# Self attention in one core's kernel: values projected between keys and queries

## The chip, the cores and the metric

The kernel runs on one core of a Trainium2 chip. The metric is the device time of one execution in microseconds; of several runs the median is given. Engines are named TensorE (PE in the profile, with its weight loads as PEld), VectorE (DVE), ScalarE (ACT), GpSimd (POOL) and SyncE (SP).

## What is computed

The program is a two-layer network on 64 sequences of 32 tokens with 256 features: cross attention to a context, self attention, a mixture of experts, and the same three kinds again. Only the first self attention is touched by the change:

```python
kqv = jnp.einsum('bse,fe->bsf', x, W_kqv)
k, q, v = jnp.split(kqv, 3, axis=-1)          # 16 heads of 16 features
...
score = jnp.einsum('bhqd,bhkd->bhqk', q, k) / scale + bias[None]
score = jnp.where(causal[None, None], score, -jnp.inf)
attn = jax.nn.softmax(score, axis=-1)
out = jnp.einsum('bhqk,bhkd->bhqd', attn, v)
```

It is called as `x = x + _L0_attn_ref(_layernorm(x, axis=-1), L0_attn_W_kqv)`. All arithmetic is in fp32.

## The kernel before

The 2048 tokens stand as 16 tiles of 128 rows (`TILES`), each tile four sequences (`BPT`) of 32 tokens. `XT` holds the normalised tokens turned round, features on the partitions. The stage lies between two barriers of all engines, so no other stage overlaps it. Each engine has its own program, written out without a loop on the device; semaphores in the table `S` order them.

For one tile t TensorE does six things:

- *keys* (L962): 4 matmuls into `ps_k`; VectorE's `mask` (L1085, two operations) writes them into `k_own`, each head in its own columns
- *queries* (L970): 4 matmuls into the first half of `ps_qv`; ScalarE's `take_q` (L1044) copies them to `q_t`
- *values* (L979): 32 small matmuls into the second half of the same `ps_qv`; ScalarE's `take_v` (L1058, four copies) brings them to `v_own`
- *scores* (L1016): 16 matmuls into `ps_s`, from `q_t` and `k_own`
- *turning* (L991): 4 transposes of the normalised probabilities; `take_turned` (L1050) copies them on ScalarE
- *attending* (L1003): 16 matmuls of turned probabilities and values into `ps_o`; VectorE's `add` (L1116) adds them to `X`

Each fp32 matmul stands in the trace as two records, each transpose as one.

Between scores and turning lies the softmax: VectorE adds the bias (L1098), takes the maximum (L1100) and subtracts it (L1102) in `shift`; ScalarE takes the exponential (L1038); VectorE's `normalise` sums (L1106), inverts (L1108) and multiplies (L1112).

The engines work on different tiles at one time. In round j, TensorE's order is: project keys and queries of tile j+3, turn tile j, attend tile j-1, project the values of tile j+3, score tile j+3. VectorE's is: shift tile j+2, normalise tile j, mask tile j+3, add tile j-1. ScalarE's is: exponential of tile j+2, `take_q` of j+3, `take_turned` of j, `take_v` of j+3. The first three rounds have no turning, the last four no projection. What is not yet ready at the head of an engine's program holds all behind it.

`project_values` begins with a wait for the copy of the same tile's queries:

```python
def project_values(t):
    pe.wait_ge(S["q_copied"], t + 1)
```

`score` waits for the masked keys, the copied queries and the bias added to the tile before (which frees `ps_s`). `ps_k`, `ps_qv`, `q_t` and `k_own` have two buffers each, `v_own` five, `ps_s`, `ps_t` and `ps_o` one.

Of the kernel before, what the change touches and what calls it, by code (L numbers as in the profile page):

```python
# [20 lines left out]
BATCH, SEQ, D = 64, 32, 256  # L21
CTX = 257
TOKENS = BATCH * SEQ
P = 128
TILES = TOKENS // P
BPT = P // SEQ
KT = D // P
# [878 lines left out]
def self_attention(nc, A, X, XT, ident):  # L906
# [7 lines left out]
    with Space(nc, "self") as sp:  # L914
        w = sp.sb("w", [P, KT, 3 * D])
# [10 lines left out]
        ps_qv = [sp.ps(f"ps_qv{s}", [P, 2, D]) for s in range(2)]  # L926
# [6 lines left out]
        S = {n: sp.sem(n) for n in names}  # L933

        with sp.block() as block:

            @block.sync
            def _(sync):
                sync.dma_start(w[:, :, :], A["L0_attn_w"]).then_inc(S["loaded"], 16)
                for r in range(2):  # L940
                    part = slice(r * HALF_ROWS, (r + 1) * HALF_ROWS)
                    sync.dma_start(own[part, :], A["own16"][part, r * RUN:(r + 1) * RUN]).then_inc(S["own_loaded"], 16)
                for b in range(BPT):
                    sync.dma_start(bias[b * SEQ:(b + 1) * SEQ, :, :].rearrange("q (g h) k -> q g h k", h=RUN),
                                   A["alibi"].rearrange("(h q) g k -> q g h k", q=SEQ)).then_inc(S["bias_loaded"], 16)
# [6 lines left out]
            @block.tensor  # L952
            def _(pe):
                pe.wait_ge(S["loaded"], 16)

                def project(t):
                    cols = slice(t * P, (t + 1) * P)
                    if t >= 2:
                        pe.wait_ge(S["k_masked"], KT * (t - 1))
                    for m in range(KT):  # L960
                        for c in range(KT):
                            last = nc.tensor.matmul(ps_k[t % 2][:, m * P:(m + 1) * P], w[:, c, m * P:(m + 1) * P],  # L962
                                                    XT[:, c, cols], start=(c == 0), stop=(c == KT - 1))
                    last.then_inc(S["k_made"], 1)
                    if t >= 2:
                        pe.wait_ge(S["q_copied"], t - 1)
                        pe.wait_ge(S["v_copied"], t - 1)
                    for m in range(KT):
                        for c in range(KT):
                            last = nc.tensor.matmul(ps_qv[t % 2][:, 0, m * P:(m + 1) * P], w[:, c, D + m * P:D + (m + 1) * P],  # L970
                                                    XT[:, c, cols], start=(c == 0), stop=(c == KT - 1))
                    last.then_inc(S["q_made"], 1)

                def project_values(t):
                    pe.wait_ge(S["q_copied"], t + 1)
                    for b in range(BPT):
                        for h in range(RUN):
                            for c in range(KT):
                                last = nc.tensor.matmul(  # L979
                                    ps_qv[t % 2][h * SEQ:(h + 1) * SEQ, 1, b * GROUPS * HD:(b + 1) * GROUPS * HD],  # L980
                                    XT[:, c, t * P + b * SEQ:t * P + (b + 1) * SEQ],
                                    w[:, c, 2 * D:3 * D].rearrange("p (g h d) -> p h g d", g=GROUPS, h=RUN)[:, h, :, :],
                                    start=(c == 0), stop=(c == KT - 1))
                    last.then_inc(S["v_made"], 1)

                def turn(t):
                    pe.wait_ge(S["normed"], t + 1)
                    if t >= 1:
                        pe.wait_ge(S["t_copied"], t)
                    for g in range(GROUPS):  # L990
                        last = nc.tensor.transpose(ps_t[:, g, :],  # L991
                                                   probs[t % 2][:, g * RUN:(g + 1) * RUN, :].rearrange("p h k -> p (h k)"), ident[:, :])
                    last.then_inc(S["turned"], 1)

                def attend(t):
                    pe.wait_ge(S["t_copied"], t + 1)
                    pe.wait_ge(S["v_copied"], t + 1)
                    if t >= 1:
                        pe.wait_ge(S["added"], t)
                    for g in range(GROUPS):  # L1000
                        for b in range(BPT):
                            rows = slice(b * SEQ, (b + 1) * SEQ)
                            last = nc.tensor.matmul(ps_o[rows, g * RUN * HD:(g + 1) * RUN * HD], probs_t[t % 2][:, g, rows],  # L1003
                                                    v_own[t % VB][:, b, g, :, :].rearrange("p h d -> p (h d)"), start=True, stop=True)
                    last.then_inc(S["attended"], 1)

                def score(t):
                    pe.wait_ge(S["k_masked"], KT * (t + 1))
                    pe.wait_ge(S["q_copied"], t + 1)
                    if t >= 1:  # L1010
                        pe.wait_ge(S["biased"], t)
                    for c in range(KT):
                        for b in range(BPT):
                            for r in range(2):
                                part = slice(r * HALF_ROWS, (r + 1) * HALF_ROWS)
                                last = nc.tensor.matmul(  # L1016
                                    ps_s[b * SEQ:(b + 1) * SEQ, r, c * P:(c + 1) * P],
                                    q_t[t % 2][part, c, b * SEQ:(b + 1) * SEQ],
                                    k_own[t % 2][part, c, b, :, :].rearrange("p h k -> p (h k)"), start=True, stop=True)
                    last.then_inc(S["scored"], 1)  # L1020

                for j in range(-3, TILES + 1):
                    if j + 3 < TILES:
                        project(j + 3)
                    if 0 <= j < TILES:
                        turn(j)
                    if 1 <= j:
                        attend(j - 1)
                    if j + 3 < TILES:
                        project_values(j + 3)  # L1030
                    if j + 3 < TILES:
                        score(j + 3)

# [1884 lines left out]
```

## Time and profile before

| | us |
|---|---|
| median of 3 runs | 3395.26 (3394.12 to 3400.7) |
| the profiled execution | 3402.02 |
| its span on the core | 3400.2 |
| self attention, first matmul to last addition | 625.4 to 755.8 |
| TensorE busy over the span | 2862.3 (84%) |
| VectorE busy over the span | 2053.6 (60%) |
| ScalarE busy over the span | 1683.2 (50%) |
| mean granted TensorE clock, share of full speed | 0.926 |

The self attention is about 4% of the span, so its rows are read in its own stretch of the timeline. Times are from the start of the span. In a timeline row the first number is the start, the second how long the merged group lasted; what stands in brackets is how long the engine had been idle before it and what released it ("issue": nothing that the profile shows).

### The profile page before, as it was taken

The page shows a single profiled execution, that of the slowest core. Times are in us where ns is not written, and L with a number is a line of the kernel's source. Part 1 is how long each engine was busy: PE and PEld are TensorE (multiplying, and loading weights), DVE is VectorE, ACT ScalarE, POOL GpSimd, SP SyncE. Part 2 cuts the span into 40 slices and gives each one's busy share as a digit, 9 for nine tenths or more (in the row PEclk, how much of TensorE's full clock was granted, in tenths as well). Part 3 has the DMA queues.
Part 4 walks back from the last instruction along what each step waited for, and adds up shares of the span by engine and source line. Part 5 has one row for each costly group of instructions (what it writes and reads, how often), then busy time and mean ns, then how long its engine had stood idle before and what let it go on. Part 6 is the DMA issues. An engine that isn't in the chain of part 4 may idle for free. (4 is left out here: it accounts for less than half of the span.)

```text
span 3400.2 us, 63093 instructions
## 1 busy us (share of the span) xinstructions
PE 2862.3 (84%) x20167; PEld 2297.8 (68%) x20167; DVE 2053.6 (60%) x4200; ACT 1683.2 (50%) x3874; POOL 1259.9 (37%) x1245
## 2 busy tenths in 40 slices
PE   5999998653399999489999999997768968887998
PEld 4888887542266666377778787886357727766887
DVE  3676765665533333367777777764288658855776
ACT  3666665330122222166666666674466547643332
POOL 2333434002233333344444444431077517730110
PEclk8999999885699999789999999999889979997999
DMA  1111110001266666412121212110000000000001
GB/s 56 34 34 31 34 31 19 14 2 40 91 197 201 194 202 197 146 46 62 50 62 50 62 50 62 50 51 32 1 1 1 1 0 1 1 1 24 24 23 34
DMA packets 114933, 187.87 MB, mean 55 GB/s; under 512 B 21298, under 2 KB 75892, under 8 KB 114180
## 3 DMA queue, kind: packets, MB, share of 16 engines
q1 hardware_dynamic: 95474, 129.27, 12.1%
q0 software_dynamic: 15360, 48.25, 5.1%
q10 hardware_dynamic: 3986, 8.83, 0.7%
q8 instruction: 71, 1.16, 0.1%
q14 instruction: 42, 0.34, 0.0%
HBM read 147.53 MB, written 38.70 MB: 55 GB/s over the span
## 5 line engine op out<-in xcount | busy, mean ns | idle before, releaser
L2638 POOL TENSOR_TENSOR mamba_scan_inp<-mamba_dtu,mamba_scan_b_all 128x512 f32<-128x512 f32 x256 | 320.0, 1274 | 105.1 <-ACT mamba_scan_b_all L2655 50.7
L2763 DVE TENSOR_TENSOR_SCAN mamba_scan_h<-mamba_scan_dec,mamba_scan_inp 128x512 f32<-128x512 f32 x256 | 298.2, 1208 | 30.5 <-ACT mamba_scan_dec L2662 27.7
L711 POOL DMA_INDIRECT chosen_rows<-table,top_slots x192 | 181.7, 946 | 285.0 <-DVE chosen_y L821 235.0
L1871 PE MATMUL cross_ps_s<-cross_kv_t,cross_q_keys 128*128 128x290 f32 x1536 | 255.2, 308 | 20.1 <-ACT cross_kv_t L2053 15.6
L1871 PEld LDWEIGHTS cross_ps_s<-cross_kv_t,cross_q_keys 128*128 128x128 f32 x1536 | 223.6, 192 | 52.0 <-issue 22.2
L1318 POOL TENSOR_TENSOR cross_in_probs<-cross_in_probs,cross_in_row 128x514 f32<-128x514 f32 x128 | 133.6, 1044 | 316.6 <-DVE cross_in_row L1533 316.6
L2077 ACT ACTIVATE cross_probs<-cross_ps_s,cross_row 128x289 f32<-128x289 f32 x256 | 128.5, 502 | 189.9 <-DVE cross_row L2272 189.8
L1905 PE MATMUL cross_ps_z<-cross_probs_t,cross_kv 128*128 128x512 f32 x768 | 219.4, 407 | 1.1
L2662 ACT ACTIVATE mamba_scan_dec<-mamba_dt,mamba_decay 128x496 f32<-128x496 f32 x256 | 173.2, 679 | 80.9 <-DVE mamba_scan_h L2763 80.9
L361 PE MATMUL moe_experts_pair<-moe_experts_x,moe_experts_wgu 128*128 128x512 f32 x816 | 199.6, 394 | 15.7 <-POOL moe_experts_wd L337 15.7
L821 DVE TENSOR_SCALAR chosen_y<-chosen_ps_y,chosen_rows 128x256 f32<-128x256 f32 x192 | 81.2, 478 | 208.8 <-PE chosen_ps_y L751 208.8
L2708 PE MATMUL mamba_scan_ps_y<-ident,mamba_scan_weighed 128*128 128x128 f32 x1536 | 196.6, 279 | 0.0
L2703 PE MATMUL mamba_scan_ps_t<-ident,mamba_scan_h 128*128 128x128 f32 x1024 | 156.1, 287 | 40.7 <-ACT mamba_scan_weighed L2670 30.3
L751 PE MATMUL chosen_ps_y<-chosen_wd,chosen_hidden 128*128 128x256 f32 x768 | 181.3, 386 | 5.7 <-DVE chosen_hidden L831 1.4
L2708 PEld LDWEIGHTS mamba_scan_ps_y<-ident,mamba_scan_weighed 128*128 128x128 f32 x1536 | 186.0, 196 | 0.0
L751 PEld LDWEIGHTS chosen_ps_y<-chosen_wd,chosen_hidden 128*128 128x128 f32 x768 | 140.6, 190 | 60.0 <-issue 43.5
L361 PEld LDWEIGHTS moe_experts_pair<-moe_experts_x,moe_experts_wgu 128*128 128x128 f32 x816 | 150.3, 190 | 44.4 <-POOL moe_experts_wd L337 15.8
L785 ACT COPY chosen_x_t<-chosen_ps_x 128x384 f32<-128x384 f32 x128 | 55.1, 482 | 241.9 <-PE chosen_ps_x L735 241.9
L1459 ACT ACTIVATE cross_in_probs<-cross_in_ps_s,cross_in_row 128x257 f32<-128x257 f32 x256 | 119.3, 472 | 111.0 <-DVE cross_in_row L1528 111.0
L2703 PEld LDWEIGHTS mamba_scan_ps_t<-ident,mamba_scan_h 128*128 128x128 f32 x1024 | 116.5, 145 | 78.3 <-ACT mamba_scan_weighed L2670 45.7
L1905 PEld LDWEIGHTS cross_ps_z<-cross_probs_t,cross_kv 128*128 128x128 f32 x768 | 136.8, 189 | 28.3 <-DVE cross_probs_t L2263 7.7
L2272 DVE TENSOR_REDUCE cross_row<-cross_ps_s 128x1 f32<-128x289 f32 x256 | 114.7, 449 | 68.1 <-PE cross_ps_s L1871 68.0
(333 smaller groups left out, 7013.6 us busy)
## 6 DMA issues: line engine op xcount, KB each, us to landing
chosen_wgu<-in_L_ffn_up SPq DMA_DIRECT2D x64, 384.0 KB, 3.7
y_rows<-chosen_y SPq DMA_DIRECT2D x64, 384.0 KB, 2.5
cross_in_ctx_t<-in_ctx_t SPq DMA_DIRECT2D x64, 257.0 KB, 2.7
cross_raw<-in_ctx SPq DMA_DIRECT2D x64, 256.0 KB, 2.8
cross_kv_tail<-tail_parts SPq DMA_DIRECT2D x64, 99.0 KB
chosen_wd<-in_L_ffn_down SPq DMA_DIRECT2D x64, 96.0 KB
tail_parts<-cross_latent_parts SPq DMA_DIRECT2D x48, 128.0 KB
moe_experts_wgu<-in_L_ffn_up SPq DMA_DIRECT2D x17, 256.0 KB, 2.6
```

The costliest lines, as they stand in the source:

```text
L361: last = nc.tensor.matmul(pair[n % 2][:, half, :], wgu_parts[s][a][:, k, col:col + FP], x[b][:, k, q * NB:(q + 1) * NB], start=(k == 0 and ...
L711: nc.gpsimd.indirect_dma_start(rows[e % 4][:, r, :], None, table[:, :], bass.IndirectOffsetOnAxis(ap=slots[:, e, r:r + 1], axis=0)).then_i ...
L751: last = nc.tensor.matmul(ps_y[:, r, :], hidden[s % 2][:, j, r * P:(r + 1) * P], wd[s][:, j, :], start=(j == 0), stop=(j == 1))
L1318: nc.gpsimd.tensor_tensor(probs[s][:, 2 * r:2 * r + 2, :], probs[s][:, 2 * r:2 * r + 2, :], row[s][:, 2, 2 * r:2 * r + 2].rearrange("p (g ...
L1871: last = nc.tensor.matmul(ps_s[:, g % 2, 0:COLS], q_keys[a][:, c, s4, g * P:(g + 1) * P], kv_t[s2][b][:, c, :], start=(c == 0 and a + b == 0),
L1905: nc.tensor.matmul(ps_z[:, c, :], kv_parts[s4 % 2][a][:, n, c * P:(c + 1) * P], probs_t[b][:, n, :], start=(n == 0 and a + b == 0), stop=F ...
L2077: nc.scalar.activation(probs[s2][:, g, 0:KEYS], ps_s[:, g % 2, 0:KEYS], ACT.Exp, bias=row[s2][:, 0, g:g + 1], accum_out=row[s2][:, 1, g:g ...
L2638: nc.gpsimd.tensor_tensor(inp[c][:, :], dtu[:, c, q * NQ:(q + 1) * NQ], b_all[s][:, :], ALU.mult).then_inc(fed, 1)
L2662: nc.scalar.activation(dec[c % 2][:, :].rearrange("p (b s) -> p b s", s=SEQ)[:, :, 1:], steps[:, :, 1:], ACT.Exp, scale=decay[:, c, bass.d ...
L2703: last = nc.tensor.transpose(ps_t[b % 2][:, c * P:(c + 1) * P], h[s][c][:, b * P:(b + 1) * P], ident[:, :])
L2708: last = nc.tensor.matmul(ps_y[:, b, c * P:(c + 1) * P], weighed[b][:, c * P:(c + 1) * P], ident[:, :], start=False, stop=False, skip_grou ...
L2763: v.tensor_tensor_scan(h[s][c][:, :], dec[c % 2][:, :], inp[c][:, :], 0.0, ALU.mult, ALU.add).then_inc(scanned, 1)
```

## The change

The values' matmuls move into `project`, ahead of the queries' matmuls; the function `project_values`, its call and its wait for `q_copied` go. The waits that stood ahead of the queries (queries and values of tile t-2 copied) now stand ahead of the values.

```diff
                     if t >= 2:
                         pe.wait_ge(S["q_copied"], t - 1)
                         pe.wait_ge(S["v_copied"], t - 1)
-                    for m in range(KT):
-                        for c in range(KT):
-                            last = nc.tensor.matmul(ps_qv[t % 2][:, 0, m * P:(m + 1) * P], w[:, c, D + m * P:D + (m + 1) * P],
-                                                    XT[:, c, cols], start=(c == 0), stop=(c == KT - 1))
-                    last.then_inc(S["q_made"], 1)
-
-                def project_values(t):
-                    pe.wait_ge(S["q_copied"], t + 1)
                     for b in range(BPT):
                         for h in range(RUN):
                             for c in range(KT):
...
                                     start=(c == 0), stop=(c == KT - 1))
                     last.then_inc(S["v_made"], 1)
+                    for m in range(KT):
+                        for c in range(KT):
+                            last = nc.tensor.matmul(ps_qv[t % 2][:, 0, m * P:(m + 1) * P], w[:, c, D + m * P:D + (m + 1) * P],
+                                                    XT[:, c, cols], start=(c == 0), stop=(c == KT - 1))
+                    last.then_inc(S["q_made"], 1)
...
                     if 1 <= j:
                         attend(j - 1)
-                    if j + 3 < TILES:
-                        project_values(j + 3)
                     if j + 3 < TILES:
                         score(j + 3)
```

The first place is TensorE in one round with all six parts, from j = 1 on. Before, one round reads (keys, queries, turning, attending, values, scores):

```order
L962 MATMUL self_ps_k<-XT,self_w 128x128 x4
L970 MATMUL self_ps_qv<-XT,self_w 128x128 x4
L991 MATMUL self_ps_t<-ident,self_probs 128x128 x4
L1003 MATMUL self_ps_o<-self_v_own,self_probs_t 32x64 x16
L979 MATMUL self_ps_qv<-self_w,XT 32x64 x32
L1016 MATMUL self_ps_s<-self_k_own,self_q_t 32x128 x16
```

The values (32x64 x32) stand between attending and scores. In the changed kernel, where lines below the diff have other numbers, the same round on TensorE reads:

```order
L962 MATMUL self_ps_k<-XT,self_w 128x128 x4
L971 MATMUL self_ps_qv<-self_w,XT 32x64 x32
L979 MATMUL self_ps_qv<-XT,self_w 128x128 x4
L988 MATMUL self_ps_t<-ident,self_probs 128x128 x4
L1000 MATMUL self_ps_o<-self_v_own,self_probs_t 32x64 x16
L1013 MATMUL self_ps_s<-self_k_own,self_q_t 32x128 x16
```

The 32 values' matmuls have moved ahead of the queries, and scores follow attending.

The second place is TensorE at tile 1, in the rounds before the first turning, with its waits. The semaphores carry the names of an earlier stage that used the same numbers: cross0_in_ctx_loaded0 is `q_copied`, cross0_in_loaded is `k_masked`, cross0_in_end_copied is `biased`. Before:

```order
L962 MATMUL self_ps_k<-XT,self_w 128x128 x4
L970 MATMUL self_ps_qv<-XT,self_w 128x128 x4
L979 MATMUL self_ps_qv<-self_w,XT 32x64 [waits cross0_in_ctx_loaded0]
L979 MATMUL self_ps_qv<-self_w,XT 32x64 x31
L1016 MATMUL self_ps_s<-self_k_own,self_q_t 32x128 [waits cross0_in_end_copied,cross0_in_ctx_loaded0,cross0_in_loaded]
L1016 MATMUL self_ps_s<-self_k_own,self_q_t 32x128 x15
```

The first of the values' matmuls waits for the queries' copy. In the changed kernel, the same tile on TensorE:

```order
L962 MATMUL self_ps_k<-XT,self_w 128x128 x4
L971 MATMUL self_ps_qv<-self_w,XT 32x64 x32
L979 MATMUL self_ps_qv<-XT,self_w 128x128 x4
L1013 MATMUL self_ps_s<-self_k_own,self_q_t 32x128 [waits cross0_in_end_copied,cross0_in_ctx_loaded0,cross0_in_loaded]
L1013 MATMUL self_ps_s<-self_k_own,self_q_t 32x128 x15
```

That wait is gone; the scores' wait for the same copy stays. On the other engines the order of instructions is the same in both kernels.

## Rows read from the trace of the kernel before

**Rows 1.** Merged timeline of TensorE's matmuls, one undisturbed tile.
```profile
682.61 0.66 PE L991 MATMUL self_ps_t<-ident,self_probs 128*128 128x128 f32 x4 [2.00 <-DVE self_probs L1112]
683.20 0.65 PE L1003 MATMUL self_ps_o<-self_v_own,self_probs_t 128*32 128x64 f32 x32
683.67 1.15 PE L979 MATMUL self_ps_qv<-self_w,XT 128*32 128x64 f32 x64
684.75 0.67 PE L1016 MATMUL self_ps_s<-self_k_own,self_q_t 64*32 64x128 f32 x32
685.35 1.16 PE L962 MATMUL self_ps_k<-XT,self_w 128*128 128x128 f32 x8
686.34 1.06 PE L970 MATMUL self_ps_qv<-XT,self_w 128*128 128x128 f32 x8
689.40 0.66 PE L991 MATMUL self_ps_t<-ident,self_probs 128*128 128x128 f32 x4 [2.00 <-DVE self_probs L1112]
```

**Rows 2.** The same timeline, VectorE in the same tile: mask, addition, bias, probabilities.
```profile
682.48 1.28 DVE L1085 TENSOR_TENSOR self_k_own<-self_ps_k,self_own 128x512 f32<-128x512 f32 x2
683.92 0.42 DVE L1116 TENSOR_TENSOR X<-X,self_ps_o 128x256 f32<-128x256 f32 x1 [0.16 <-PE self_ps_o L1003]
685.52 0.69 DVE L1098 TENSOR_TENSOR self_soft<-self_ps_s,self_bias 128x512 f32<-128x512 f32 x1 [1.18 <-PE self_ps_s L1016]
...
688.65 0.69 DVE L1112 TENSOR_TENSOR self_probs<-self_shifted,self_row 128x512 f32<-128x512 f32 x1
```

**Rows 3.** The same timeline, a weight load after a change of tile shape.
```profile
685.34 0.97 PEld L962 LDWEIGHTS self_ps_k<-XT,self_w 128*128 128x128 f32 x8 [0.20 <-issue]
```

**Rows 4.** The same timeline, ScalarE: exponential and the queries' copy.
```profile
687.70 0.63 ACT L1038 ACTIVATE self_shifted<-self_shifted 128x512 f32<-128x512 f32 x1 [1.31 <-DVE self_shifted L1102]
...
688.35 0.37 ACT L1044 COPY self_q_t<-self_ps_qv 128x256 f32<-128x256 f32 x1
```

**Rows 5.** Merged timeline, the first four tiles on VectorE, TensorE and ScalarE.
```profile
631.83 1.16 PE L962 MATMUL self_ps_k<-XT,self_w 128*128 128x128 f32 x8
...
632.01 0.69 DVE L1098 TENSOR_TENSOR self_soft<-self_ps_s,self_bias 128x512 f32<-128x512 f32 x1 [3.09 <-PE self_ps_s L1016]
...
634.06 1.28 DVE L1085 TENSOR_TENSOR self_k_own<-self_ps_k,self_own 128x512 f32<-128x512 f32 x2
...
634.87 0.37 ACT L1044 COPY self_q_t<-self_ps_qv 128x256 f32<-128x256 f32 x1
...
635.29 1.17 PE L979 MATMUL self_ps_qv<-self_w,XT 128*32 128x64 f32 x64 [1.41 <-ACT self_q_t L1044]
...
637.17 0.69 DVE L1098 TENSOR_TENSOR self_soft<-self_ps_s,self_bias 128x512 f32<-128x512 f32 x1 [1.82 <-PE self_ps_s L1016]
...
642.29 0.69 DVE L1098 TENSOR_TENSOR self_soft<-self_ps_s,self_bias 128x512 f32<-128x512 f32 x1 [1.79 <-PE self_ps_s L1016]
...
645.96 1.28 DVE L1085 TENSOR_TENSOR self_k_own<-self_ps_k,self_own 128x512 f32<-128x512 f32 x2
...
648.55 0.69 DVE L1098 TENSOR_TENSOR self_soft<-self_ps_s,self_bias 128x512 f32<-128x512 f32 x1 [1.32 <-PE self_ps_s L1016]
```

**Rows 6.** Timeline of VectorE, the bias of the last tile.
```profile
738.86 0.69 DVE L1098 TENSOR_TENSOR self_soft<-self_ps_s,self_bias 128x512 f32<-128x512 f32 x1 [2.66 <-PE self_ps_s L1016]
```

**Rows 7.** Timeline of TensorE, idle times without a releaser: shortest, longest, last.
```profile
693.00 0.44 PE L1016 MATMUL self_ps_s<-self_k_own,self_q_t 64*32 64x128 f32 x11 [0.84 <-issue]
...
701.06 0.22 PE L979 MATMUL self_ps_qv<-self_w,XT 128*32 128x64 f32 x1 [1.49 <-issue]
...
738.32 0.45 PE L1016 MATMUL self_ps_s<-self_k_own,self_q_t 64*32 64x128 f32 x15 [1.20 <-issue]
```

**Rows 8.** Busy time by stretch, ahead of and in two falls of clock.
```profile
core 0: us, PE busy (x) PEld busy (x) DVE busy (x) ACT busy (x) POOL busy (x), PEclk, DMA share, GB/s
657.00:661.00 4.00, 2.02 (x18) 1.83 (x18) 3.79 (x7) 1.00 (x2) 0.00 (x0) 1.00 0.02 4
661.50:664.50 3.00, 3.00 (x113) 2.83 (x116) 0.82 (x2) 0.79 (x2) 0.00 (x0) 0.50 0.02 5
...
716.00:719.00 3.00, 1.41 (x13) 1.22 (x11) 2.79 (x6) 1.38 (x4) 0.00 (x0) 1.00 0.00 0
719.50:722.50 3.00, 3.00 (x82) 2.67 (x85) 1.48 (x3) 0.58 (x1) 0.00 (x0) 0.50 0.02 5
```

**Rows 9.** DMA queues between 600 and 760 us: packets, MB, share of 16 engines.
```profile
q8 instruction: 19, 0.31, 0.9%
```

## Prediction

> **What bounds the kernel now.** I read the page first: one span of 3400.2 us on one core, TensorE busy for 84% of it. The self attention stage is only some 130 us of that, so every gain here is small against the whole, and I went straight to the merged timeline of the stage, TensorE first, then VectorE and ScalarE.
>
> An undisturbed tile repeats every 6.79 us. Taking TensorE's turning at 682.61 as zero: attending starts at +0.59, values at +1.06, scores at +2.14 and end at +2.81; then keys at +2.74 and queries at +3.73 to +4.79, and then TensorE stands still for 2.00 us until the next turning at +6.79, released by VectorE's probabilities [rows 1]. VectorE starts the softmax of the next tile (adding the bias) at 685.52, 0.10 us after the scores end, having idled 1.18 us for them; its softmax and normalising operations run without a gap to 689.34, and 0.06 us later TensorE turns [rows 1, 2]. So the two engines hand one loop back and forth: VectorE 3.82 us, TensorE turning, attending, values and scores 2.81 us, and the two hand-overs of 0.10 and 0.06. Values are 1.08 us of that loop, while TensorE's wait of 2.00 us is inside it too. That wait is the place to look at.
>
> **What the change moves.** Values leave the serial part between turning and scores and go between keys and queries, into the time when VectorE works and TensorE waits. Nothing is added or removed but one wait: values no longer wait for the queries' copy. VectorE, ScalarE and the DMA queues keep their order.
>
> *The steady tile.* Without the values, the scores could start at +1.06, but they also need VectorE's masked keys: the second mask ends at 682.48 + 1.28 = 683.76, +1.15, and with the hand-over of 0.06 the scores start at +1.21 [rows 1, 2]. They last 0.67 and end at +1.88; the bias follows 0.10 later at +1.98, where it was +2.91. VectorE's own queue does not stop it: the addition to X starts at +1.31 and ends at +1.73 [rows 2]. The saving is 0.93 us, not the 1.08 us that values take, and the period becomes 5.86 us. VectorE then idles 0.25 us per tile where it idled 1.18; it is nearly the bound.
>
> *Does the moved work fit?* Keys start 0.60 after the scores, at +1.81; values 0.99 later at +2.80; they take 1.08; queries run from +3.88 for 1.06 to +4.94 [rows 1]. The next turning is at +5.86: 0.92 us to spare. Going from one tile shape of the array to the next costs weight loading 0.20 us of idle time between scores and keys [rows 3]; the new order has two such changes more, keys to values and values to queries, so 0.40 at that row's price, and 0.52 is still spare. Lower bound of this price nothing, and up to 0.46 each it is covered. I count it at nothing.
>
> *The queries' copy, now later.* ScalarE's exponential starts 2.18 us after the bias, so at +4.16, and lasts 0.63 [rows 2, 4]. The queries are there at +4.94; the copy of 0.37 us ends by +5.4. The scores that need it start at 5.86 + 1.21 = +7.07, so 1.7 us to spare. Behind the copy in ScalarE's queue stands the copy of the turned probabilities, which cannot start before +5.86 anyway. The copies of the values come straight after that one instead of waiting for TensorE; nobody waits for them before the attending of their tile, three tiles later.
>
> *The first tiles.* There, values wait for the queries' copy, which stands behind the exponential: at 635.29 after 1.41 us [rows 5]. Tile 1 in the new order: keys at 631.83 as now, values +0.99, queries +1.08 more, ending 1.06 later at 634.96; copy to about 635.39, scores at 635.44, bias 0.77 later at 636.21 instead of 637.17: 0.96 saved. Tile 2, counted from tile 1's bias: queries end at 2.96, exponential over at 2.74, copy to 3.39, scores 3.44 and bias 4.21, where the rows have 642.29 - 637.17 = 5.12: 0.91 saved. Tile 3 has a turning and no attending: second mask at 645.96 + 1.28 = 647.24, bias 0.83 later at 648.07 instead of 648.55: 0.48 saved. Tile 0 does the same work in a different order, copy exposed in both: nothing. The last tiles have no projections: nothing.
>
> *Undisturbed sum:* 0.96 + 0.91 + 0.48 + 12 x 0.93 = 13.5 us.
>
> *The disturbed tiles.* From the bias of tile 3 at 648.55 to that of tile 15 at 738.86 are 12 periods and 90.3 us [rows 5, 6]; twelve of 6.79 would be 81.5. The 8.8 us of difference have two causes. In four tiles TensorE stands without any releaser at the end of the values or inside the scores, 0.84 to 1.49 us each; the shortest, the longest and the last stand in [rows 7]. In two the granted clock falls from 1.00 to 0.50, that is from 2.4 to 1.2 GHz, for about 3 us just as turning, attending and values run; ahead of both falls TensorE was busy for about half the time (2.02 of 4.00 us, 1.41 of 3.00) [rows 8].
>
> For the stalls my reading, not shown by these rows, is instruction supply: 19 instruction transfers of 16 KB fall on the stage [rows 9], and the stalls come at the end of the run in which TensorE goes through its instructions fastest, attending, values and scores, 128 matmul records in 2.2 us. The new order cuts that run in two: attending and scores with 64 records, then keys, 8 records in 0.99 us, then the 64 of the values. A stall that moves into keys, values or queries has 0.92 us of cover and shows at most 1.49 - 0.92 = 0.57. For the clock: TensorE's idle time per tile goes from 2.00 in 6.79 us to about 1.07 in 5.86 (0.92 and the 0.15 before the scores), so it should fall less often. Bounds: nothing left of the 8.8, or all of it, or beyond it a fully exposed 1.49 in each of 12 tiles, 17.9. I take 1.5 left: one fall of the clock or three stalls that stick out by half a microsecond, nearer to the lower end since the shape of both causes changes.
>
> The Trainium skill ("Runtime: NRT & Kernel Launch", section on instruction fetch mechanics) says that the sequencer fetches the next 16 KiB page while it executes the current one, and that the crossing is mostly hidden. If the stalls are such crossings, the trace disagrees, since 1.49 us are open in rows 7. By the page none would be left in the new order and the saving would be near the 22.3 us of the lower bound; the rows alone allow that and less.
>
> **Sum.** 13.5 + 8.8 - 1.5 = 20.8 us. The profiled execution took 3402.0 us (span 3400.2), so 3381.2 for its like. The median of the three timed runs, 3395.3, is 6.8 lower, and the saving is the same there: 3374.5, rounded to 3375.
>
> **Rivals.**
> *The disturbances stay as large.* Only the undisturbed sum is gained, 13.5: 3381.8. For it: both causes are outside this kernel's order of waits, and I know the stalls' cause by inference only. Against: both sit in the 2.00 us gap or right behind it, and the change alters that. With half of them left, 3377.
>
> *The supply of instructions becomes the bound.* The same records go through in 5.86 instead of 7.5 us, and a stall within attending or scores has no cover. One of 1.49 in each of 12 tiles costs 17.9; the saving shrinks to 13.5 + 8.8 - 17.9 = 4.4, so 3390.9, no change that can be measured. Against it: four stalls in 12 tiles now, and the wait for the probabilities, directly ahead of attending, still gives supply time to catch up.
>
> *Changing the array's shape costs far more than the row says; slower.* Values now have a change of shape on both sides. Two changes per tile have to eat the spare 0.92, the saving of 0.93 and the disturbances' 8.8 / 12 = 0.73 before the kernel gets slower, so it decides from 2.58 / 2 = 1.29 us each. At 1.6 each, 0.62 a tile over 13 tiles, 8 us: 3403. Against it: the nearest row has 0.20, six times less. The Trainium skill ("TensorEngine Tiling (Array Packing)", section Tiling Modes) speaks for this rival in kind: a change of tiling mode drains TensorE, while moving among the tiles of one mode does not. The trace agrees in kind, with the 0.20 of rows 3 as the size.
>
> *The change does not act:* scores might wait for the later queries' copy instead. That takes 1.7 us more than worked out, and I put it into the no-change case.
>
> **How the numbers follow.** Forecast 0.74, with an own range of 3368 to 3380; disturbances unchanged 0.17 (3378 to 3386); supply as the bound or no effect 0.06; slower through changes of shape 0.03. A measurement of this kernel can tell about 0.2%, 6.8 us, from no change: below 3388.5 is faster. The first two cases lie there, 0.91; same 0.06; slower 0.03. The range from 3367 to 3386 holds the first two and takes in half the spread of the three runs, 3.3 us, on either side of the forecast and of the first rival's centre.
>
> **What would show it.** Right: in an undisturbed tile the turnings are 5.86 us apart, TensorE's wait for the probabilities is about 0.5 to 0.9 instead of 2.00, scores start 0.06 after the second mask, and VectorE's wait for scores is about 0.25. In the first tiles the waits of the values for the queries' copy are gone. From tile 3's bias to tile 15's there are 70 to 73 us instead of 90.3. Wrong: scores released by ScalarE's query copy; TensorE without a wait before turning; long gaps between keys, values and queries; stalls without a releaser in attending or scores of most tiles; or a granted clock at half for longer than before. If the stage shortens as said and the time does not, the loss is in later stages, whose instructions are the same.

## The result

The changed kernel takes 3382.65 us (median of six runs, 3377.04 to 3385.17) where the kernel before, timed beside it, takes 3396.53 (3393.53 to 3400.7). The ratio is 0.995 with a 95% interval of 0.9939 to 0.996, that is 13.6 to 20.7 us less, 17.0 in the middle; the two medians themselves lie 13.9 apart. 3375 was forecast, 7.7 us too fast. The measured time lies inside the range that was stated for the whole, 3367 to 3386, but outside the 3368 to 3380 put on the forecast itself; it falls among the 3378 to 3386 put on the rival of unchanged disturbances.

The profiled execution of the changed kernel has a span of 3375.3 us, with the same number of instructions as before:

```profile
span 3375.3 us, 63093 instructions
...
PE 2855.8 (85%) x20167; PEld 2290.8 (68%) x20167; DVE 2053.5 (61%) x4200; ACT 1682.8 (50%) x3874; POOL 1262.0 (37%) x1245
```

The stage itself came out nearly as worked out. The merged timeline of the changed kernel, one tile, TensorE with one row of its weight loads, VectorE and ScalarE in order of time (start, length, and in brackets the idle time before and its releaser); these rows answer to [rows 1, 2, 4]:

```profile
663.92 1.28 DVE L1080 TENSOR_TENSOR self_k_own<-self_ps_k,self_own 128x512 f32<-128x512 f32 x2
...
664.05 0.42 PEld L988 LDWEIGHTS self_ps_t<-ident,self_probs 128*128 128x128 f32 x4 [0.89 <-DVE self_probs L1107]
664.05 0.66 PE L988 MATMUL self_ps_t<-ident,self_probs 128*128 128x128 f32 x4 [0.70 <-DVE self_probs L1107]
...
664.64 0.65 PE L1000 MATMUL self_ps_o<-self_v_own,self_probs_t 128*32 128x64 f32 x32
...
665.25 0.67 PE L1013 MATMUL self_ps_s<-self_k_own,self_q_t 64*32 64x128 f32 x32
665.36 0.42 DVE L1111 TENSOR_TENSOR X<-X,self_ps_o 128x256 f32<-128x256 f32 x1 [0.16 <-PE self_ps_o L1000]
...
665.85 1.16 PE L962 MATMUL self_ps_k<-XT,self_w 128*128 128x128 f32 x8
666.03 0.69 DVE L1093 TENSOR_TENSOR self_soft<-self_ps_s,self_bias 128x512 f32<-128x512 f32 x1 [0.25 <-PE self_ps_s L1013]
...
666.94 1.17 PE L971 MATMUL self_ps_qv<-self_w,XT 128*32 128x64 f32 x64
...
668.04 1.16 PE L979 MATMUL self_ps_qv<-XT,self_w 128*128 128x128 f32 x8
...
669.24 0.37 ACT L1039 COPY self_q_t<-self_ps_qv 128x256 f32<-128x256 f32 x1 [0.41 <-PE self_ps_qv L979]
...
669.90 0.66 PE L988 MATMUL self_ps_t<-ident,self_probs 128*128 128x128 f32 x4 [0.70 <-DVE self_probs L1107]
```

From turning to turning, the period of a tile, 5.85 us pass (669.90 - 664.05); 5.86 was worked out, and 6.79 it was. Scores start 0.05 after the second mask ends (663.92 + 1.28 = 665.20) and 0.61 after attending starts, VectorE waits 0.25 us for scores where it waited 1.18, and the values stand in the gap: TensorE's wait ahead of turning is 0.70 instead of 2.00.

From tile 3's bias to tile 15's (the stretch, from here on) 70.08 us pass (642.72 to 712.80) instead of 90.3 [rows 5, 6]; twelve undisturbed periods of 5.85 would be 70.2. Of the disturbed tiles nothing is left on the path. The granted clock stays at full speed throughout that stretch, and one idle time without a releaser is left, inside the values, covered. Busy time by stretch (PE, PEld, DVE, ACT, POOL, then granted clock, DMA share, GB/s), which answers to [rows 8], and TensorE's timeline, which answers to [rows 7]:

```profile
643.00:711.00 68.00, 60.41 (x1709) 49.91 (x1708) 61.09 (x106) 33.69 (x81) 0.00 (x0) 1.00 0.01 4
```

```profile
697.29 0.64 PE L971 MATMUL self_ps_qv<-self_w,XT 128*32 128x64 f32 x22 [0.22 <-issue]
```

The first tiles gained less than forecast. Tile 1's scores and the rows that lead to them, which answer to [rows 5]:

```profile
627.64 1.16 PE L962 MATMUL self_ps_k<-XT,self_w 128*128 128x128 f32 x8
627.81 0.69 DVE L1093 TENSOR_TENSOR self_soft<-self_ps_s,self_bias 128x512 f32<-128x512 f32 x1 [3.49 <-PE self_ps_s L1013]
...
628.73 1.17 PE L971 MATMUL self_ps_qv<-self_w,XT 128*32 128x64 f32 x64
...
629.84 1.16 PE L979 MATMUL self_ps_qv<-XT,self_w 128*128 128x128 f32 x8
...
629.87 1.28 DVE L1080 TENSOR_TENSOR self_k_own<-self_ps_k,self_own 128x512 f32<-128x512 f32 x2
...
631.03 0.37 ACT L1039 COPY self_q_t<-self_ps_qv 128x256 f32<-128x256 f32 x1 [0.42 <-PE self_ps_qv L979]
...
631.50 0.67 PE L1013 MATMUL self_ps_s<-self_k_own,self_q_t 64*32 64x128 f32 x32 [0.51 <-DVE self_k_own L1080]
```

Keys, values and queries take 3.36 us from 627.64 to 631.00 where the sum had 3.13. The scores go 0.10 after the queries' copy ends (631.40); the profile names the second mask, but that was done at 631.15 (629.87 + 1.28). Tile 0's bias to tile 3's takes 14.91 us instead of 16.54: 1.63 saved, not 2.35.

So the stage, from its first matmul to its last addition's start, is 108.4 us instead of 129.9, 21.5 less, while the timed runs lost some 14 to 17. Where the rest is was the first question for the experiments.

### The profile page after: what moved, and what is told of

Same layout as the page of the kernel before. It is cut to its first block and busy times, and to the rows that moved or that the text cites. A ratio compares the mean times of both kernels' runs of the same rounds, so it can differ in the third digit from the quotient of the medians.

```text
span 3375.3 us, 63093 instructions
## 1 busy us (share of the span) xinstructions
PE 2855.8 (85%) x20167; PEld 2290.8 (68%) x20167; DVE 2053.5 (61%) x4200; ACT 1682.8 (50%) x3874; POOL 1262.0 (37%) x1245
## 3 DMA queue, kind: packets, MB, share of 16 engines
q8 instruction: 71, 1.16, 0.1%
```

## Experiments

**Is the profile of before an ordinary one?** The kernel before, with no edit, was profiled three times more, and the changed kernel once more, with five more timed runs.

> The kernel before, unchanged, profiled a second time: it asks how much of the 21.9 us that the stage lost between the two profiles belongs to this one profile of before. Theory (the four idle times without a releaser come from the supply of instructions, the two falls of the clock from TensorE's idle time): the idle times stand in the same rounds of the stage again, 3.5 to 5 us in all, the falls of the clock may stand elsewhere or be more or fewer; from tile 3's bias to tile 15's 87 to 93 us. Rival (both are chance): idle times in other rounds, and the stretch anywhere between 81.5 (undisturbed) and 95.

> The kernel before, profiled a third time. The timed runs lost some 16 to 17 us where 20.8 were forecast; the stage, from its first matmul to its last addition, lost 21.5 us against the first profile of before and 17.1 against the second. Theory (the first profile caught an execution with more falls of the clock and longer idle times than usual, so the term for the disturbed tiles was taken too large): from tile 3's bias to tile 15's 84 to 88 us, the stage 123 to 127 us. Rival (90 us is usual, and the changed kernel loses some 4 us in a later stage): 89 to 92 us and a stage of 129 to 131 us.

> The kernel before, profiled a fourth time, for the same question: by the theory the mean of the four profiles from tile 3's bias to tile 15's is 86 to 88 us, by the rival 89 or more.

> The changed kernel, unchanged, profiled again and timed in five more rounds. Theory: the stage is as before, 70.1 us from tile 3's bias to tile 15's within 0.5, and what the runs differ by (3377 to 3385) lies in other stages; ratio to before 0.994 to 0.996. Rival (the good profile was a lucky one): the stretch is 3 us or more longer, with idle times or falls of the clock in it.

| profile | tile 3's bias to tile 15's | stage | falls of the clock among these tiles |
|---|---|---|---|
| before, first | 90.31 | 129.90 | 2 |
| before, second | 86.03 | 125.75 | 1 |
| before, third | 85.60 | 125.23 | 1 |
| before, fourth | 89.93 | 129.56 | 2 |
| changed, first | 70.08 | 108.44 | 0 |
| changed, second | 70.09 | 108.67 | 0 |

The four of before have a mean of 87.97 us, just within the 86 to 88 of the theory, with two executions near 90 and two near 86 (the second, at 86.03, is below the 87 to 93 that was expected of it); the disturbed tiles' share over 81.5 is 6.5 us in the mean, not 8.8. The stage's mean is 127.6, and the changed kernel's 108.6, so 19.1 us go on average. The idle times without a releaser come back in the same rounds: 6, 7 and 12 in all four, 1 in two. In the second profile the three exposed ones make 2.72 us, where 3.5 to 5 were expected. TensorE's timeline in the second profile of before, the same three places with 11, 1 and 15 records after them as in [rows 7]:

```profile
688.64 0.44 PE L1016 MATMUL self_ps_s<-self_k_own,self_q_t 64*32 64x128 f32 x11 [1.12 <-issue]
...
696.70 0.27 PE L979 MATMUL self_ps_qv<-self_w,XT 128*32 128x64 f32 x1 [0.68 <-issue]
...
732.53 0.45 PE L1016 MATMUL self_ps_s<-self_k_own,self_q_t 64*32 64x128 f32 x15 [0.92 <-issue]
```

Their places are fixed by the program, their length is not. The falls of the clock move about. In the second profile of before one lies round the idle time that ends at 696.70; busy time by stretch ahead of it, in it and after it:

```profile
644.00:694.00 50.00, 34.44 (x1036) 29.48 (x1040) 37.77 (x65) 21.58 (x50) 0.00 (x0) 1.00 0.01 2
694.50:697.50 3.00, 2.32 (x83) 1.90 (x81) 0.27 (x1) 0.48 (x2) 0.00 (x0) 0.50 0.00 0
697.50:732.00 34.50, 24.35 (x749) 20.64 (x732) 26.17 (x45) 15.47 (x37) 0.00 (x0) 1.00 0.01 3
```

The five new runs of the changed kernel have a median of 3377.92 us, the runs of before beside them 3394.84, ratio 0.9952 (0.9939 to 0.9966): 16.3 us less. The rest of the program does not take the gain back: from the last addition to the end of the span there are 2644.4, 2648.9, 2642.3 and 2644.9 us in the four profiles of before (mean 2645.1), and 2645.6 in both of the changed kernel. The rival with a loss in a later stage falls. The 19.1 of the profiles lies inside both intervals. The four profiled executions of before took 3398.8 us in the mean, 2 to 4 us above the medians of its timed runs (3396.5 and 3394.8), so they may hold more disturbance than an ordinary execution; no run shows it, since only profiled executions have a trace.

**Does the place among the projections matter?** Values behind the queries, with their wait for the copy kept:

```diff
                     if j + 3 < TILES:
                         project(j + 3)
+                        project_values(j + 3)
...
-                    if j + 3 < TILES:
-                        project_values(j + 3)
                     if j + 3 < TILES:
                         score(j + 3)
```

> Values also in the gap, but behind the queries and with their wait for the queries' copy: keys, queries, values, turning. Theory (values must not stand behind ScalarE's copy, which stands behind the exponential): counted from the bias, the exponential ends at 2.81, the copy at 3.20, values run from 3.25 to 4.33, so the turning comes at about 4.40 instead of 3.87; the period is about 6.4 us, from tile 3's bias to tile 15's 76 to 77 us, and tiles 1 and 2 gain nothing over before; some 8 us slower than the changed kernel and some 13 faster than before. Rival (the gap is enough, the order in it does not matter): 70.1 us and the time of the changed kernel.

3383.68 us, ratio 0.9969 (0.9959 to 0.9978); 5.8 us slower than the changed kernel beside it, which has 3377.92. The period is 6.30 us and the stretch 75.6. The merged timeline, from the exponential to the scores:

```profile
674.74 0.63 ACT L1037 ACTIVATE self_shifted<-self_shifted 128x512 f32<-128x512 f32 x1 [1.42 <-DVE self_shifted L1101]
...
675.39 0.37 ACT L1043 COPY self_q_t<-self_ps_qv 128x256 f32<-128x256 f32 x1
...
675.69 0.69 DVE L1111 TENSOR_TENSOR self_probs<-self_shifted,self_row 128x512 f32<-128x512 f32 x1
...
675.82 1.17 PE L979 MATMUL self_ps_qv<-self_w,XT 128*32 128x64 f32 x64 [1.38 <-ACT self_q_t L1043]
676.30 1.28 DVE L1084 TENSOR_TENSOR self_k_own<-self_ps_k,self_own 128x512 f32<-128x512 f32 x2
...
676.92 0.66 PE L991 MATMUL self_ps_t<-ident,self_probs 128*128 128x128 f32 x4
...
677.50 0.65 PE L1003 MATMUL self_ps_o<-self_v_own,self_probs_t 128*32 128x64 f32 x32
...
678.09 0.67 PE L1016 MATMUL self_ps_s<-self_k_own,self_q_t 64*32 64x128 f32 x32
```

The queries' copy goes when ScalarE's exponential is over, although the queries are long made; TensorE waits 1.38 us for it, and with the values behind it the turning comes 0.54 after the probabilities (675.69 + 0.69 = 676.38). So the gap alone is not what pays: the place in the gap brings the period from 6.79 to 6.30 us, the removed wait the rest to 5.85. The theory holds to 0.1 us in the period; the stretch is 0.4 below the 76 to 77 expected, the loss against the changed kernel 5.8 us where some 8 were.

The same rows bear on what holds the scores. Here the masks are done at 677.58 (676.30 + 1.28), 0.51 ahead of the scores, and still these start 0.59 after attending. In the changed kernel it is 0.61. So the masks delay the scores of the changed kernel by only some 0.02 us.

**What are the idle times without a releaser?** The kernel before with 32 needless matmuls (64 records) ahead of the first projection:

```diff
+                for n in range(8 * KT * KT):
+                    nc.tensor.matmul(ps_k[0][:, 0:P], w[:, 0, 0:P], XT[:, 0, 0:P], start=True, stop=True)
                 for j in range(-3, TILES + 1):
```

> The kernel before with 32 needless matmuls ahead of the first projection, so that every later instruction of TensorE stands half of a 16 KB transfer later; the result is not touched. Before has its idle times without a releaser in rounds 1, 6, 7 and 12. Theory (supply of instructions): they leave these rounds and come to rounds 2, 3, 8 and 9, perhaps 4, about as long. Rival (something in the rounds themselves, or in the copies): they stay in rounds 1, 6, 7 and 12. Either way the stage starts some 8 us later for the added work.

TensorE's timeline:

```profile
677.20 0.42 PE L1016 MATMUL self_ps_s<-self_k_own,self_q_t 64*32 64x128 f32 x9 [0.84 <-issue]
685.38 1.05 PE L1016 MATMUL self_ps_s<-self_k_own,self_q_t 64*32 64x128 f32 x31 [0.60 <-issue]
715.00 1.05 PE L970 MATMUL self_ps_qv<-XT,self_w 128*128 128x128 f32 x8 [0.35 <-issue]
721.15 0.44 PE L1016 MATMUL self_ps_s<-self_k_own,self_q_t 64*32 64x128 f32 x13 [0.85 <-issue]
728.94 0.33 PE L979 MATMUL self_ps_qv<-self_w,XT 128*32 128x64 f32 x3 [1.22 <-issue]
```

These are rounds 3, 4, 9 and 10, in round 9 once more in the queries, where it is covered. None stands in rounds 1, 6, 7 or 12. I had said 2, 3, 8 and 9, perhaps 4: right that they move, wrong by about one round in how far. In hindsight, if the 19 transfers [rows 9] carry the stage's 2368 matmul records and as many weight loads, they are some 125 matmuls with their loads each. A round has 148, so a boundary between two transfers comes some 20 records earlier in each round, and 64 records put ahead are worth about three rounds: what stood in rounds 6, 7 and 12 stands in 3, 4 and 9. The rows bear this out: up to the end of the scores 11, 33 (1 of the values and 32 of the scores) and 15 records were left after the idle times of before, and 9, 31 and 13 are left here. Round 10 would answer to a round 13, which projects nothing. What moves with the place of the code is not a matter of the rounds' own work. The supply of instructions is what fits, but it stays an inference: in the first profile of before no instruction transfer runs during any of the four idle times, and the one ahead of each is over before it begins.

The Trainium skill ("Runtime: NRT & Kernel Launch", section on instruction fetch mechanics) says that crossing a 16 KiB boundary of the instructions is mostly hidden. If these idle times are such crossings, the kernel before disagrees, with 0.57 to 1.49 us open in rounds 6, 7 and 12 of every profile; the changed one agrees, where 0.22 us in one profile and 0.28 and 0.42 in the other were left, all under cover.

**What makes the clock fall?** The kernel before with each tile's queries made twice over, so that the gap is half filled and nothing else moves:

```diff
-                    for m in range(KT):
+                    for m in [m for again in range(2) for m in range(KT)]:
                         for c in range(KT):
                             last = nc.tensor.matmul(ps_qv[t % 2][:, 0, m * P:(m + 1) * P], w[:, c, D + m * P:D + (m + 1) * P],
```

> The kernel before with every tile's queries' matmuls made twice over: the gap of 2.00 us ahead of the turning is half filled with needless work, nothing else is moved. In 12 rounds each, the two profiles of before had two falls and one fall of the granted clock, the half-page kernel four, the changed kernel none in either profile. Theory (the falls come from TensorE's idle gap): the undisturbed period stays 6.79 us and no fall of the clock stands between tile 3's bias and the last scores. Rival (the falls have to do with the values' place or come by chance): one to four falls again, about 1.5 us each. The idle times without a releaser may move to other rounds in either case.

Busy time by stretch, up to the last scores:

```profile
634.00:733.00 99.00, 81.23 (x2215) 70.87 (x2213) 71.75 (x124) 44.12 (x103) 0.00 (x0) 1.00 0.01 3
```

No fall in 99 us, an undisturbed period of 6.78, and the whole at 84.9 us is a little shorter with more work in it; what is left over 81.5 are idle times without a releaser (0.85, 0.71, 1.21). The four profiles of before and that of the kernel with 32 needless matmuls ahead, with the 2.00 us gap, had 2, 1, 1, 2 and 4 falls (the first of the four just ahead of tile 3's bias); this one, the two of the changed kernel and the one of the order keys, queries, values had none, nor had the three kernels below. One profile alone could have been luck; together they speak for the theory that the falls come with the idle gap.

**How much cover is left?** The changed kernel with the same doubled queries.

> The changed kernel with every tile's queries' matmuls made twice over (the same numbers), so that some 1.0 us of work more stands in the gap ahead of the turning. Theory (the gap covers what is left of it, 0.70 us in the changed kernel's trace, and the rest shows): the period goes from 5.85 to about 6.15 us, TensorE's wait for the probabilities disappears and VectorE's wait for scores grows by 0.3; from tile 3's bias to tile 15's 73 to 74.5 us. Rival (work ahead of the turning is not covered, the gain came from the removed wait): period 6.8 us, 82 us. Second rival (VectorE alone sets the period): 70.1 us as before.

The period stays at 5.85 us (one is 6.34, the others 5.80 to 5.91) and the stretch at 70.67: the time is that of the second rival, and the theory was wrong by 0.3 us. That VectorE alone sets the period, as this rival had it, is not shown, since it still waits 0.25 us for scores. In the timeline the sixteen records end into the turning, which keeps its time:

```profile
673.02 2.05 PE L979 MATMUL self_ps_qv<-XT,self_w 128*128 128x128 f32 x16
...
674.91 0.62 PE L988 MATMUL self_ps_t<-ident,self_probs 128*128 128x128 f32 x4
...
676.85 0.69 DVE L1093 TENSOR_TENSOR self_soft<-self_ps_s,self_bias 128x512 f32<-128x512 f32 x1 [0.25 <-PE self_ps_s L1013]
```

The eight records more take 0.89 us (2.05 - 1.16), and that much was to be had: in the changed kernel the weight loads' row at 664.05 waits 0.89 us for the probabilities where the matmuls' row shows 0.70. The shown end of a group of matmuls is not the point from which the next can start: here the turning starts at 674.91, while the queries' row ends at 675.07. Only the first tiles, which have no gap, paid (tiles 1 and 2 each 5.35 us instead of 4.46 and 4.67).

**What binds next?** VectorE idles 0.25 + 0.16 us in each period, because the probabilities stand behind the next tile's shift in its queue. The changed kernel with one more swap:

```diff
-                    if 0 <= j + 2 < TILES:
-                        shift(j + 2)
                     if 0 <= j < TILES:
                         normalise(j)
+                    if 0 <= j + 2 < TILES:
+                        shift(j + 2)
```

> The changed kernel with one more move, on VectorE alone: a round normalises tile j ahead of the softmax's shift of tile j+2. Theory (in the changed kernel VectorE still waits 0.25 us per tile for scores plus 0.16 ahead of the addition, because the probabilities stand behind the shift in its queue): without these waits the period is VectorE's own work, 5.60 to 5.65 us; from tile 3's bias to tile 15's 67 to 68 us, 2 to 4 us less than the changed kernel in time. Rival (something else, as TensorE's 4.9 us of work with its waits, is the bound): 70 us and no change against the changed kernel.

3366.53 us, ratio 0.9916 (0.99 to 0.9933), some 28 us less than before and 11 less than the changed kernel's 3377.92, where 2 to 4 less were expected. The period is 5.26 us, below the 5.60 expected, and the stretch 63.4 instead of 67 to 68. The merged timeline of VectorE:

```profile
673.40 1.28 DVE L1080 TENSOR_TENSOR self_k_own<-self_ps_k,self_own 128x512 f32<-128x512 f32 x2
...
674.60 0.41 DVE L1111 TENSOR_TENSOR X<-X,self_ps_o 128x256 f32<-128x256 f32 x1
...
674.92 0.68 DVE L1101 TENSOR_REDUCE self_row<-self_shifted 128x16 f32<-128x512 f32 x1
...
676.61 0.69 DVE L1093 TENSOR_TENSOR self_soft<-self_ps_s,self_bias 128x512 f32<-128x512 f32 x1
```

No wait of VectorE is left, and operations that do not need each other overlap by about 0.1 us (mask and addition, addition and sum), where the hand-overs had 0.16 and 0.25 of idling. Then the masking was given to ScalarE as well:

```diff
-                    for c in range(KT):
-                        nc.vector.tensor_tensor(
...
+                def mask(t):
...
+                    for h in range(RUN):
+                        nc.scalar.activation(k_own[t % 2][:, :, :, h, :],
+                                             ps_k[t % 2][:, 0:KT * P].rearrange("p (c b k) -> p c b k", c=KT, k=SEQ), ACT.Copy,
+                                             scale=own[:, h:h + 1]).then_inc(S["k_masked" if h == RUN - 1 else "k_acc"], 1)
```

> As the one before, and the keys' masking goes from VectorE (two operations, 1.28 us per tile) to ScalarE (four scaled copies of 256 elements per partition, about 0.37 each by the queries' copy, 1.5 us). Theory (VectorE is the bound once its waits are gone, ScalarE has 2.7 us to spare): VectorE's work falls to 4.35 us per tile, ScalarE's rises to 4.6, and TensorE's 4.9 to 5.1 us become the bound; from tile 3's bias to tile 15's 59 to 62 us, 9 to 13 us less than the changed kernel, about 0.992 of before. Rival (ScalarE's queue becomes the bound, since the queries' copy stands behind the masking there): period 5.5 us or more and at most 4 us less than the changed kernel.

3375.55 us, ratio 0.994 (0.9924 to 0.9957): 9 us slower than the swap alone, and 2.4 less than the changed kernel where 9 to 13 were expected. The rival was right. The waits between 650 and 718 us (total, times, longest):

```profile
DVE X L1110 <- PE self_ps_o L1000: 21.0, 12, 2.2
...
PE self_ps_s L1013 <- ACT self_k_own L1040: 11.2, 12, 1.3
```

TensorE waits for ScalarE and VectorE for TensorE; periods alternate between 5.52 and 6.29 us. Busy sums of 4.35, 4.6 and 4.9 us said that it would fit; the order in ScalarE's queue (masking behind the exponential, the queries' copy behind the masking) decided otherwise.

## Why the prediction was right in its direction, and what it missed

- *The steady tile.* 0.93 us saved per tile was forecast, 0.94 came; scores 0.05 after the second mask, VectorE's idle time of 0.25, and the copy's late place without effect, as worked out. But the size of one step was wrong and the number right by luck: without the masks the scores were to start 0.47 after attending does, as the values did, and the masks were to hold them 0.15 longer. Attending to scores takes 0.59 of itself, with a change of tile shape between them, and the masks add 0.02.
- *Changes of tile shape.* They were costed at nothing, with cover up to 0.46 each. In the steady tile the two named, on either side of the values, are covered. In the first tiles, which have no cover, they cost: keys to values 1.09 instead of 0.99, queries at 1.16 instead of 1.06, about 0.1 us each and not the 0.20 taken from [rows 3]. The Trainium skill's rule that a change of tiling mode drains TensorE ("TensorEngine Tiling (Array Packing)", section Tiling Modes) agrees with that in kind.
- *The first tiles.* 1.63 instead of 2.35 us. Some 0.25 in each of tiles 1 and 2 are those changes of shape and the hand-over to the scores; another 0.2 are slower scores in tile 2 (0.94 us instead of 0.67), for a cause that no row shows. Tile 0, put at nothing, lost: from the first matmul to its bias 6.97 and 7.20 us in the changed kernel's two profiles, 6.57 to 6.68 in the four of before. The granted clock stood at 0.50 for about the first 5 us of this tile in all six profiles, so its loss is not that of the changes of shape at full clock alone; no run separates the two. The cover that the sum counted on is not there in these tiles. (Tile 2's exponential is over at 2.80 by the rows, not 2.74; the queries' end at 2.96 decides there either way.)
- *The disturbed tiles.* 1.5 of 8.8 us were expected to be left; nothing was. Both readings fit the runs: with half the gap filled no fall of the clock was left, and the idle times move with the place of the code.
- *The step that failed* is "the saving is the same there", from the profiled execution to the median of the runs. The profile of before was 6.8 us above that median, and part of this was the disturbed tiles themselves: 8.8 us in that profile, 6.5 in the mean of four. Taking 8.8 off a median counts 2.3 us that the mean of the four does not hold. That, 0.7 of tiles 1 to 3 and 0.5 of tile 0 make 3.5 us, against 1.5 won on the disturbances that were to stay: 18.8 by this sum, 19.1 by the stage's means, where 20.8 were forecast. The timed runs say 16 to 17 by their ratios, 13.9 and 16.9 by their medians, with an interval that ends at 20.7; the remaining 2 to 5 us are not explained by any profile, and their cause stays open.
- *Rivals and range.* Disturbances as large as before, supply as the bound, dear changes of shape and scores held by the later copy all failed in the steady tile. That the stated range held the time is luck in part: 3382.65 lies in the piece of it that came from the first of these rivals.

## What to carry to other kernels

Two engines that hand one loop back and forth both look half idle; the work to move is what one of them does inside the loop but does not need for the other's next step, and it must go where no wait for a queue on a third engine stands in front of it (here 0.45 us per tile). After such a move read again what the waiting engine's queue has ahead of the released operation: swapping two blocks on VectorE gave another 11 us. When a term of the sum comes from disturbances, profile the kernel before more than once, and do not carry it over to a median.

## What the runs showed of the hardware

- The idle times without a releaser stand at fixed places of the program, and 64 more matmul records ahead bring them three rounds earlier, to within 2 records of the same place in the round. Where the run of 128 small matmul records was split by 8 long ones and partly moved into the gap, they went from up to 1.49 us to at most 0.42.
- With half of a gap of 2.00 us filled with needless matmuls the granted clock stayed at 1.00 for 99 us, where the kernel before fell to 0.50 once or twice.
- TensorE took 0.89 us more work without a longer period, as much as the wait on the weight loads' row (0.89) and more than that on the matmuls' row (0.70).
- Scores follow attending, of another tile shape, 0.59 us after its start, where values of the same shape followed at 0.47 [rows 1].
